# A decoder layer on eight cores: routing weights and selector over 128 rows, fold weights by ScalarE's queue, the opening reordered

**Profile.** One profiled execution on the slowest core, in us unless ns is written; L12 is line 12 of the kernel. 1 busy time (PEld: TensorE's weight loads), 2 busy tenths in 40 slices (PEclk: granted clock), 3 DMA queues, 4 the chain that ended last, 5 costly groups with the idle time before them and its releaser, 6 DMA issues.

```text
span 146.3 us, 3284 instructions; the slowest of 8 cores (141.4 to 146.3 us)
## 1 busy us (share of the span) xinstructions
PE 131.2 (90%) x1277; PEld 102.2 (70%) x1277; DVE 98.2 (67%) x257; ACT 72.8 (50%) x141; POOL 30.1 (21%) x50
## 2 busy tenths in 40 slices
PE   7699985799867986999998899999999999999991
PEld 2234984588746975887877777878867787888770
DVE  1165498995799569778797964766985454455531
ACT  3044498755993852566685842234932341322221
POOL 7255429970077012100020000200000000000000
PEclk9955599857996599599999999999999999999999
DMA  4799800000000016000000000000000001000001
GB/s 65 203 268 323 305 26 0 0 4 2 7 0 4 0 31 278 0 4 0 0 4 2 0 0 4 0 0 0 0 0 4 0 2 36 0 0 4 2 0 36
DMA packets 2415, 5.92 MB, mean 40 GB/s; under 512 B 224, under 2 KB 1632, under 8 KB 2016
## 3 DMA queue, kind: packets, MB, share of 16 engines
q1 hardware_dynamic: 2400, 5.71, 13.0%
HBM read 5.45 MB, written 0.26 MB: 39 GB/s over the span
## 4 chain that ended last, share of the span: by engine, by line
PE 66%; DVE 20%; issue 5%; ACT 4%; DMA 4%; SPq 0%; DVEq 0%; ACTq 0%
PE bank L1268 13%; PE bank L1014 9%; PE bank L1015 8%; PE bank L1016 8%; PE bank L1251 6%; PE bank L1034 4%; PE bank L1020 4%; PE bank L1186 4%; DMA fold<-fold_in 4%; DVE negm L770 3%; PE bank L1166 2%; DVE expf L716 2%; PE bank L1079 1%; PE bank L1204 1%; DVE os_flat L716 1%
## 5 line engine op out<-in xcount | busy, mean ns | idle before, releaser
L532 ACT ACTIVATE phi<-bank,rt 128x256 f32<-128x256 f32 x34 | 16.0, 475 | 33.5 <-PE bank L1016 33.5
L1268 PE MATMUL bank<-expf,raw_gate 128*128 128x256 f32 x68 | 23.0, 426 | 0.0
L836 DVE SCALAR_TENSOR_TENSOR upm<-bank,rt,phi 128x256 f32<-128x256 f32 x22 | 10.7, 484 | 13.5 <-ACT phi L532 13.4
L1014 PE MATMUL bank<-XTH,CH 128*128 128x256 f32 x32 | 12.1, 377 | 3.9 <-DVE os_flat L723 1.8
L1014 PE MATMUL bank<-XTH,GATE 128*128 128x256 f32 x34 | 14.9, 437 | 0.1
L1268 PEld LDWEIGHTS bank<-expf,raw_gate 128*128 128x128 f32 x68 | 10.3, 188 | 4.3 <-DVE expf L836 0.3
L1251 PE MATMUL bank<-WT,KB 64*128 64x256 f32 x32 | 12.2, 383 | 0.0
L1014 PEld LDWEIGHTS bank<-XTH,CH 128*128 128x128 f32 x32 | 7.9, 248 | 5.4 <-DVE phi L723 1.8
L488 ACT ACTIVATE KB<-KS,xat 128x512 fp32r<-128x512 f32 x16 | 10.7, 714 | 1.3 <-DVE KS L756 1.3
L770 DVE TENSOR_REDUCE negm<-bank 128x4 f32<-128x512 f32 x16 | 10.3, 684 | 1.5 <-PE bank L1166 1.4
L1015 PE MATMUL bank<-XTL,CH 128*128 128x256 f32 x32 | 10.9, 341 | 0.0
(11 more groups left out here) (153 smaller groups left out, 314.0 us busy)
## 6 DMA issues: line engine op xcount, KB each, us to landing
raw_gate<-gate_in SPq DMA_DIRECT2D x1, 1088.0 KB, 11.8
raw_up<-up_in SPq DMA_DIRECT2D x1, 1088.0 KB, 14.1
raw_gate<-down_in SPq DMA_DIRECT2D x1, 1088.0 KB, 4.9
xat<-xat_in SPq DMA_DIRECT2D x1, 775.5 KB, 7.5
fold<-fold_in SPq DMA_DIRECT2D x2, 192.0 KB, 5.1
X<-x_in SPq DMA_DIRECT2D x2, 128.0 KB, 3.6
ctxT<-ctx_in SPq DMA_DIRECT2D x1, 256.0 KB, 8.3
out<-XB SPq DMA_DIRECT2D x2, 128.0 KB, 1.9
```

Of the source, the lines that this page charges most:

```text
L532: act.activation(silu[n % 3], gu_bank[n % 2][:, 0:LW], ACT.Silu, bias=of(rt, RT, "gate_b")[:, u:u + 1]).then_inc(f_s, 1)
L836: dve.scalar_tensor_tensor(out=dst, in0=gu_bank[n % 2][:, LW:2 * LW], scalar=of(rt, RT, "up_b")[:, u:u + 1], in1=silu[n % 3], op0=ALU.add, ...
L1014: pe.matmul(dst, wh, mh, start=start, stop=False)
L1268: pe.matmul(dst, raw_down[:, u, :], hid[n % 4], start=first, stop=last).then_inc(f_d, 1)
```

**Old kernel.**

| | before |
|---|---|
| median of 3 runs | 146.76 us (146.64 to 147.67) |
| span of the profiled execution (slowest core) | 146.3 us |
| spans of the 8 cores | 141.4 to 146.3 us |
| TensorE busy | 131.2 us (90%), 1277 matmuls |
| VectorE busy | 98.2 us (67%) |
| ScalarE busy | 72.8 us (50%) |
| GpSimd busy | 30.1 us (21%) |
| TensorE clock, 40 slices, tenths of full | 9955599857996599599999999999999999999999 |
| chain that ended last | PE 66%, DVE 20%, issue 5%, ACT 4%, DMA 4% |
| ScalarE, 31 waits for the last gate/up matmul | 33.5 us |
| TensorE's loads waiting for the routing weights WS | 1.5 us in 2 waits |

**Reference program.**

```python
x = x + attn(_layernorm(x), w_qkv, w_out, b_out, proj)      # q, k through elu(q @ proj) + 1
x = x + xattn(_layernorm(x), ctx_512, ctx_512, Wq, bq, ...) # softmax attention
# and the experts, on h = _layernorm(x), added to x:
logits = jnp.dot(h, Wr) + br
aff = jax.nn.sigmoid(logits)
top_v, top_i = jax.lax.top_k(aff, K)                        # K = 8 of E = 32
top_w = top_v / (jnp.sum(top_v, axis=-1, keepdims=True) + 1e-09)
w_full = w_full.at[jnp.arange(T)[:, None], top_i].set(top_w)
shared = jnp.dot(silu(jnp.dot(h, Wg_s) + bg_s) * (jnp.dot(h, Wu_s) + bu_s), Wd_s) + bd_s
gate = silu(jnp.einsum('th,ehi->eti', h, Wg) + bg[:, None, :])
up = jnp.einsum('th,ehi->eti', h, Wu) + bu[:, None, :]
down = jnp.einsum('eti,eih->eth', gate * up, Wd) + bd[:, None, :]
routed = jnp.einsum('te,eth->th', w_full, down)
```

**Modification.** SEL, WS, WT and BD get 128 rows. The routing weights stand there twice, as high, low, high, low (32 rows each); the selector has ones in the first 64 rows and zeros in the others; the down bias stands in all four groups, its high part in the first two and its low part in the last two, so that one matmul takes the place of two. The two loads of the fold weights move from SyncE's queue to ScalarE's, and SyncE waits until both have landed before it issues the load of `xat` and all later ones. In the opening the first lane's transpose comes after the first fold instead of the second, and the splits on ScalarE and VectorE are ordered anew.

```diff
--- before.py
+++ after.py
@@ -174,9 +174,9 @@
 
         GATE = [sb(f"GATE{i}", [P, NU, P], F32R) for i in range(2)]
         UP = [sb(f"UP{i}", [P, NU, P], F32R) for i in range(2)]
-        SEL = KB[0][:, :, :, :].rearrange("p b j k -> p (b j) k")[0:2 * E, :, :]
+        SEL = KB[0][:, :, :, :].rearrange("p b j k -> p (b j) k")
         WR = [sb(f"WR{i}", [P, E], F32R) for i in range(2)]
-        BD = [sb(f"BD{i}", [2 * E, D], F32R) for i in range(2)]
+        BD = sb("BD", [P, D], F32R)
         lg = lanes("lg", [P, NB, E])
         sig = lanes("sig", [P, NB, E])
         zap = lanes("zap", [P, NB, E])
@@ -184,8 +184,8 @@
         wfull = lanes("wfull", [P, NB, E])
         top8 = lanes("top8", [P, NB, TOPK])
         wsum = lanes("wsum", [P, NB])
-        WS = lanes("WS", [P, NB, 2 * E], F32R)
-        WT = lanes("WT", [2 * E, LW], F32R)
+        WS = lanes("WS", [P, NB, P], F32R)
+        WT = lanes("WT", [P, LW], F32R)
 
         def halves(*tiles):
             return [b[:, i * LW:(i + 1) * LW] for b in tiles for i in range(2)]
@@ -316,13 +316,11 @@
         @block.sync
         def _(sp):
             sp.dma_start(X[0][:, :, :], x_tiles[0]).then_inc(ld_x[0], 16)
-            for half in range(2):
-                rows = slice(half * 64, half * 64 + 64)
-                sp.dma_start(fold[rows, :], fold_in[rows, :]).then_inc(ld_fold[half], 16)
-                if half == 0:
-                    sp.dma_start(consts[:, :], const_in).then_inc(ld_id, 16)
+            sp.dma_start(consts[:, :], const_in).then_inc(ld_id, 16)
             sp.dma_start(X[1][:, :, :], x_tiles[1]).then_inc(ld_x[1], 16)
             sp.dma_start(att[:, :], att_in).then_inc(ld_att, 16)
+            for half in range(2):
+                sp.wait_ge(ld_fold[half], 16)
             sp.dma_start(xat[:, :], xat_in).then_inc(ld_xat, 16)
             sp.dma_start(ctxT[:, :], ctx_in).then_inc(ld_ctx, 16)
             for i, (dst, src) in enumerate(((raw_gate, gate_in), (raw_up, up_in), (raw_down, down_in))):
@@ -435,6 +433,10 @@
 
         @block.scalar
         def _(act):
+            def load_fold(half):
+                rows = slice(half * 64, half * 64 + 64)
+                act.dma_start(fold[rows, :], fold_in[rows, :]).then_inc(ld_fold[half], 16)
+
             def fold_hi(i, qk, half):
                 act.wait_ge(fold_ps, i + 1)
                 h0 = qk * AH + 4 * half
@@ -523,7 +525,7 @@
 
             def weights_out(l):
                 act.wait_ge(r_wp[l], 1)
-                act.activation(WT[l][:, :], lane_t[l][0:2 * E, :], ACT.Copy).then_inc(r_wt[l], 1)
+                act.activation(WT[l][:, :], lane_t[l], ACT.Copy).then_inc(r_wt[l], 1)
 
             def silu_gate(n):
                 u = STEPS[n][1]
@@ -549,8 +551,8 @@
                 act.wait_ge(b_st, (XG + 1) * NB)
                 n = NP // 2
                 act.activation(SEL[:, half * n:(half + 1) * n, :].rearrange("p u (e c) -> p (u e) c", e=2),
-                               consts[0:2 * E, P + half * 2 * n:P + (half + 1) * 2 * n].unsqueeze(2)
-                               .to_broadcast([2 * E, 2 * n, FI]), ACT.Copy).then_inc(sel_ok, 1)
+                               consts[:, P + half * 2 * n:P + (half + 1) * 2 * n].unsqueeze(2)
+                               .to_broadcast([P, 2 * n, FI]), ACT.Copy).then_inc(sel_ok, 1)
 
             def value_weights_hi():
                 act.wait_ge(ld_att, 16)
@@ -566,14 +568,16 @@
                 act.wait_ge(ld_ctx, 16)
                 act.activation(HC[:, :], ctxT[:, :], ACT.Copy, scale=of(xat, XAT, "lo_c")).then_inc(c_hi_x, 1)
 
+            for half in range(2):
+                load_fold(half)
+            fold_hi(0, 1, 0)
+            norm_hi(0, 0)
+            fold_hi(1, 0, 0)
+            fold_hi(2, 1, 1)
+            norm_hi(1, 0)
             value_weights_hi()
-            fold_hi(0, 1, 0)
-            fold_hi(1, 0, 0)
-            norm_hi(0, 0)
-            fold_hi(2, 1, 1)
+            features(0)
             cross_weights_hi()
-            features(0)
-            norm_hi(1, 0)
             features(1)
             features(2)
             context_hi()
@@ -821,9 +825,11 @@
                 done(dve.reciprocal(wsum[l][:, :], wsum[l][:, :]))
                 done(dve.tensor_tensor(wfull[l][:, :, :], wsel[l][:, :, :],
                                        wsum[l][:, :].unsqueeze(2).to_broadcast([P, NB, E]), ALU.mult))
-                done(dve.tensor_copy(WS[l][:, :, 0:E], wfull[l][:, :, :]))
-                dve.tensor_tensor(WS[l][:, :, E:2 * E], wfull[l][:, :, :], WS[l][:, :, 0:E].bitcast(F32),
-                                  ALU.subtract).then_inc(r_w[l], 1)
+                parts = WS[l][:, :, :].rearrange("p b (r c e) -> p b r c e", r=2, c=2)
+                hi, lo = parts[:, :, :, 0, :], parts[:, :, :, 1, :]
+                twice = wfull[l][:, :, :].unsqueeze(2).to_broadcast([P, NB, 2, E])
+                done(dve.tensor_copy(hi, twice))
+                dve.tensor_tensor(lo, twice, hi.bitcast(F32), ALU.subtract).then_inc(r_w[l], 1)
 
             def hidden(n):
                 u = STEPS[n][1]
@@ -870,11 +876,12 @@
             def routing_weights():
                 dve.wait_ge(ld_rt, 16)
                 dve.tensor_copy(WR[0][:, :], of(rt, RT, "wr")).then_inc(rt_hi, 1)
-                dve.tensor_copy(BD[0][:, :], of(rt, RT, "bd")[0:2 * E, :]).then_inc(rt_hi, 1)
+                dve.tensor_copy(BD[:, :], of(rt, RT, "bd")).then_inc(rt_hi, 1)
                 dve.wait_ge(rt_hi, 2)
                 dve.tensor_tensor(WR[1][:, :], of(rt, RT, "wr"), WR[0][:, :].bitcast(F32),
                                   ALU.subtract).then_inc(rt_lo, 1)
-                dve.tensor_tensor(BD[1][:, :], of(rt, RT, "bd")[0:2 * E, :], BD[0][:, :].bitcast(F32),
+                low = slice(2 * E, 4 * E)
+                dve.tensor_tensor(BD[low, :], of(rt, RT, "bd")[low, :], BD[low, :].bitcast(F32),
                                   ALU.subtract).then_inc(rt_lo, 1)
 
             def expert_step(n):
@@ -885,12 +892,12 @@
             moments(0, 0)
             norm(0, 0)
             moments(1, 0)
-            value_weights_lo()
             fold_lo(0, 1, 0)
+            norm_lo(0, 0)
             norm(1, 0)
             fold_lo(1, 0, 0)
-            norm_lo(0, 0)
             fold_lo(2, 1, 1)
+            value_weights_lo()
             features_cap(0)
             norm_lo(1, 0)
             features(0)
@@ -1217,7 +1224,7 @@
             def weights_transposed(l):
                 pe.wait_ge(r_w[l], 1)
                 for b in range(NB):
-                    last = pe.transpose(lane_t[l][0:2 * E, b * P:(b + 1) * P], WS[l][:, b, :].bitcast(F32), ident[:, :])
+                    last = pe.transpose(lane_t[l][:, b * P:(b + 1) * P], WS[l][:, b, :].bitcast(F32), ident[:, :])
                 last.then_inc(r_wp[l], 1)
 
             def gate_up(n):
@@ -1269,8 +1276,7 @@
                 if n % NU == 1:
 
                     pe.wait_ge(r_wt[l], 1)
-                    for part in BD:
-                        pe.matmul(dst, part[:, :], WT[l][:, :], start=False, stop=False)
+                    pe.matmul(dst, BD[:, :], WT[l][:, :], start=False, stop=False)
 
             def sum_transposed(l):
                 pe.wait_ge(f_y[l], 1)
@@ -1285,8 +1291,8 @@
 
             warm_up()
             fold_weights(0, 1, 0)
+            norm_transposed(0, 0)
             fold_weights(1, 0, 0)
-            norm_transposed(0, 0)
             fold_weights(2, 1, 1)
             fold_weights(3, 0, 1)
             norm_transposed(1, 0)
@@ -1483,9 +1489,9 @@
     rt = put(RT, {"wr": a["L0_ffn_Wr"], "br": bias_rows(a["L0_ffn_br"]),
                   "gate_b": paired_bias(a["L0_ffn_bg"], a["L0_ffn_bg_s"]),
                   "up_b": paired_bias(a["L0_ffn_bu"], a["L0_ffn_bu_s"]),
-                  "down_b": a["L0_ffn_bd_s"].reshape(D, 1), "bd": np.tile(a["L0_ffn_bd"], (2, 1))})
-
-    const = np.concatenate([np.eye(P, dtype=f32), np.tile(np.eye(E, dtype=f32), (P // E, 1))], axis=1)
+                  "down_b": a["L0_ffn_bd_s"].reshape(D, 1), "bd": np.tile(a["L0_ffn_bd"], (4, 1))})
+
+    const = np.concatenate([np.eye(P, dtype=f32), np.eye(P, dtype=f32)[:, 0:E] + np.eye(P, k=-E, dtype=f32)[:, 0:E]], axis=1)
     return {"const": const, "fold": fold, "att": att, "xat": xat, "rt": rt,
             "gate": paired(a["L0_ffn_Wg"], a["L0_ffn_Wg_s"]), "up": paired(a["L0_ffn_Wu"], a["L0_ffn_Wu_s"]),
             "down": down}
```

**Predicted.** TensorE was taken to bound the kernel where the change acts most. From 146.8 us: less 11 (selectors), less 0.5 (bias), plus 1.5 (exposed wait), less 2 (opening) gives 134.8 us, 8 times in 10 between 131.5 and 140.

**Effect.** Run time went down by 8.5%.

The changed kernel takes 134.16 us (median of 4 runs, 133.95 to 134.99) against 147.21 us for the kernel before (4 runs, 146.64 to 148.31). The ratio is 0.915, with a 95% interval of 0.909 to 0.922: 12.5 us (11.5 to 13.4) by the ratio on 147.2 us, or 13.05 us (147.21 - 134.16) by the medians.

A forecast was written before the change was run, and what follows sets the result against it.

The forecast's parts named there:

- The step of a full expert step: Expert stage: with 128 rows a step takes 7 x 0.12 + 0.44 = 1.28 us instead of 1.66 us.
- The rival: Expert stage: unhidden loads belong to the operand-type switch, not the row count, nothing saved per step; with held packs, 148 us.
- Its other half: Opening: the held packs delay the cross-attention weights by 1.5 us; part of the 148 us no-gain case.
- The size of the saving: Expert stage: 0.34 us taken for each of 32 selector matmuls, 11 us.
- the exposed wait: Expert stage: shorter steps cover less of the second lane's routing on VectorE; 1.5 us come back as a TensorE wait.
- The joined bias matmul: Expert stage: joining the two bias matmuls of a lane gives 0.5 us more in all.
- The 2 us of the opening: Opening: fold weights issued by a second queue, large packs held, land earlier; 2 us, all on the path.
- the 4.5 us of the forecast: Opening: the first fold weights land near 4.5 us instead of 6.36 us.
- The step that was wrong: Opening: the earlier landing of the fold weights gives 2 us, all on the path.
- The half clock until 18 us: Opening: TensorE runs at half the clock until about 18 us; doubtful gains by the clock were left out.

**Why the prediction was right.**

The forecast was 134.8 us, between 131.5 and 140; 134.16 us was measured.

**The main cause is the selector matmul's row count.** The selector matmul spreads the routing weights of two experts over their rows. In an expert step it was the only matmul over 64 rows among seven over 128, and TensorE was busy in nearly all of the stage (54.2 of its 54.5 us). With that matmul alone put back to 64 rows, in the otherwise changed kernel, the 31 intervals from the first to the last selector matmul took 53.7 us instead of 43.1 and the kernel 146.3 us instead of 134.2. That is 10.6 us of the 13.05 us by which the medians differ. Behind the last selector another 0.3 us are saved: 7.3 us were left to the end with 64 rows, 7.0 with 128.

**The step of a full expert step was right.** The forecast put it at 1.28 us instead of 1.66: seven starts of 0.12 us and a down matmul of 0.44 us. The profile has 1.26 to 1.27 us. It was read from two places of the old trace: a step, where the weight loads of the selector and of the down matmul started only together with their own matmuls, and the last step, where no 64-row matmul stands between and the down matmul follows the last gate/up matmul after 0.11 us. The second is the control that made the reading safe, for it has the same change of operand type and none of rows. The rival, that the switch of operand type was the cause and not the row count, is ruled out: the types did not change and the gap went. Its other half, that the held packs delay the cross-attention weights by 1.5 us, came true on the slowest core, where they landed at 13.08 us instead of 11.55; on the median core they landed at 11.5 us instead of 12.0.

**Its mechanism, left open in the forecast, is the change of row count and not the 64 rows.** With two 64-row matmuls in a row the second added only 0.10 us to a step; its load ran under the first. The change costs 0.09 us going in (0.21 us between starts instead of 0.12) and 0.19 us coming out (0.31 instead of 0.12). Another 0.10 us follow behind the down matmul (0.35 us to the next product instead of 0.25), whose load used to start together with it and now starts 0.12 us ahead. That is 0.39 us with rounding, per step. In the Trainium skill, the page TensorEngine Tiling (Array Packing), section Key Properties, states that switching the tiling mode drains TensorE; if the step from 64 to 128 rows is such a switch, the traces agree, with these numbers.

**The size of the saving was a little low, that of the exposed wait about right.** Forecast were 11 us for the selectors less 1.5 us for routing that shorter steps no longer cover, 9.5 us in all; the kernel with only the selector at 64 rows gives 10.6 us for both together. The wait is there: at the second lane's routing weights TensorE stood for 1.46 us instead of 0.21, 1.25 us more. Against the kernel with the selector put back, where it stood for 0.31 us, it is 1.15 us more; 31 intervals of 0.39 us are 12.1 us, which less 1.15 us is 10.9 us, near the 10.6 measured. The forecast had allowed 0.34 us for each.

**The joined bias matmul** was put at 0.5 us and gave 0.96 us, for the old pair over 64 rows was a switch of its own, which the forecast did not count: it followed the down matmul after 0.63 us, the single matmul over 128 rows after 0.35. The wider routing weights took 0.09 us back; all routing edits apart from the selector measured 0.8 us.

**The 2 us of the opening are the term that stayed unsure.** The new opening alone in the old kernel gave a ratio of 0.983, 2.5 us (1.3 to 3.7), from 3 of 15 executions. On top of the 128 rows it gave 1.1 us by the medians and nothing by the ratios, and on cores with the same granted clock the first selector came 0.2 to 1.5 us earlier. The first half of the fold weights did land near the 4.5 us of the forecast: 4.4 us on the slowest core, 4.2 to 5.0 us on the eight, against 6.36 us on the slowest core before and 4.9 to 6.6 us on the eight. The step that was wrong is that TensorE starts on them 2 us earlier. On the slowest core the first fold matmul started at 5.70 us against 6.40, because the warm-up matmuls ran until then; on another core it started at 5.74 us both before and after. The old trace could have told it: its warm-up matmuls end only at 4.99 us there. What was gained came behind it: the first lane's transpose now stands behind one fold and starts at 6.7 us on the median core instead of 8.0. The half clock until 18 us that the forecast read belongs to the slowest core; the other seven had a mean granted clock of 0.83 to 0.91 in the first 20 us, it 0.74.

The first block scores came at 15.0 us instead of 18.9 on the median core, but the granted clock has a part in that: in the changed kernel the five cores with 0.97 or more in the first 20 us had them at 14.8 to 15.0 us, the three with 0.89 to 0.91 at 16.5 to 17.1 us. Which of the three parts, the second queue, the hold (SyncE's wait for the fold weights) or the order, is worth how much was not settled; the kernel without the hold spread from 134.08 to 137.28 us, too far for a verdict.

**So part of the nearness is luck.** The expert stage gave more than its terms said, 10.6 + 0.3 + 0.8 = 11.7 us against 11 - 1.5 + 0.5 = 10 us. By the medians that leaves 1.35 us of the 13.05 for the opening, against its term of 2 us, and so the errors offset each other in part.

**What to carry to other kernels.**

Look in a busy TensorE stage for a load that starts with its own matmul instead of with the one before, and then at the row count on either side. Where one short matmul stands among full ones, fill the contraction up with zero rows, or group the short ones: the fill cost TensorE nothing here, as the 128-row selector follows after 0.12 us like every other, and the switch was 0.39 us of a 1.66 us step; with two short ones in a row the second cost 0.10 us. A place in the same trace where the pattern is absent is the best control for such a reading. And where a stage is made shorter, look at once at what it covered: here the routing of the next lane took 1.25 us back. Where a load is made to land earlier, look whether the engine is free to use it: here warm-up matmuls held TensorE until 5.7 us.

**What the runs showed of the hardware that was not expected.**

- A fill with zero rows was free in time here. The record of the selector matmul over 128 rows, half of them meeting zeros, has a mean of 285 ns against 383 over 64 rows, and the step with it was shorter.
- GpSimd can hold VectorE up for a whole instruction. On a core of the kernel after, the timeline has

```profile
13.16 2.66 POOL L385 TENSOR_TENSOR WXL<-xat,WXH 128x1152 fp32r<-128x1152 f32 x1 [1.89 <-ACT WXH L563]
...
13.60 2.50 DVE L720 TENSOR_SCALAR expf<-expf 128x512 f32<-128x512 f32 x1 [0.18 <-ACT expf L455]
```

  The min over 128x512 takes 0.43 us elsewhere and ends here 0.28 us after GpSimd's subtraction. With that subtraction on VectorE (1.36 us) the min takes 0.42 us. In the Trainium skill, the page GPSIMD Engine Reference, section 1. Specifications, says that GpSimd shares its SBUF interfaces with VectorE, with contention for VectorE's instructions in a 2-port perf mode or with two SBUF inputs. The numbers agree that the two contend; the min has one input, and no run here shows its perf mode. The whole kernel's time did not show the loss.
- The cores of one execution differ by more than the opening is worth, and by the clock: the first selector matmul of the changed kernel came between 78.3 and 82.1 us, last on the two cores with a mean granted clock of 0.86 in the first 60 us and by 78.9 us on the six with 0.91 or 0.94; the stretch behind it, at a granted clock of 1.00, took 43.0 or 43.1 us on all eight. The median core does not take this out: with the same opening it has its first selector at 78.8, 79.1, 79.3 and 80.6 us in four kernels. A gain of 1 or 2 us there is seen only between cores with the same granted clock, or by more executions.
